# Causal attention begun at its first block, unread TensorE products at four joints, and row maxima split in four operations

## What was changed

- `warm` issues n products of 256 columns whose result nobody reads. It is called ahead of and behind some of the barriers, ahead of the first scores of the banded attention (60), and ahead of turning the routing weights in both mixtures (18).
- In the causal attention, y holds one block instead of all, and normalising and turning are taken apart: the first two groups of h and the first group of y come before the first step, and the others at steps 0, 5 and 9 (normalising) and 3 to 12 (turning) of the loop. The attention keeps its own copies of the means and of one over the deviation.
- The third part of the maxima is written by the subtraction itself, so there are four operations instead of five.

```diff
+    def warm(self, e, bank, n):
+
+        for _ in range(n):
+            e.matmul(self.bank(bank)[:, 0:D], self.ident_b, self.ones.bitcast(BF16), start=True, stop=True)
+
...
+            self.group(e, g, arrives)
+
+    def group(self, e, group, arrives):
+
+        k, s, G = self.kit, self.steps, self.G
+        g, n = group * G, 9 * group + self.tail * max(0, group - 1)
+        if g < NT:
+            for t in range(g, g + G):
+                arrives(e, t)
+                e.bn_stats(k.stats[:, t, :], self.src[:, t, :]).then_inc(s, 1)
+            e.wait_ge(s, n + 4)
+            for t in range(g, g + G):
+                e.bn_aggr(k.moments[:, t, :], k.stats[:, t, :]).then_inc(s, 1)
+            e.wait_ge(s, n + 8)
+            e.tensor_scalar(k.std[:, g:g + G], k.moments[:, g:g + G, 1], EPS_LN, None, ALU.add).then_inc(s, 1)
+            n += 9
+        if g > 0:
+            h = g - G
+            e.wait_ge(self.roots, g // G)
+            e.reciprocal(k.rstd[:, h:h + G], k.std[:, h:h + G]).then_inc(s, 1)
+            n += 1
+            e.wait_ge(s, n)
+            if self.gain != 1.0:
+                e.tensor_scalar(k.rstd[:, h:h + G], k.rstd[:, h:h + G], self.gain, None, ALU.mult).then_inc(s, 1)
...
+            for t in range(h, h + G):
+                e.tensor_scalar(self.dst[:, t % self.dst.shape[1], :], self.src[:, t, :], k.moments[:, t, 0:1],
+                                k.rstd[:, t:t + 1], ALU.subtract, ALU.mult).then_inc(s, 1)
+            n += G
 
     def scalar(self, e):
-        k = self.kit
         for g in range(NT // self.G):
-            part = k.std[:, g * self.G:(g + 1) * self.G]
-            e.wait_ge(self.steps, self.shifted(g))
-            e.activation(part, part, ACT.Sqrt).then_inc(self.roots, 1)
+            self.root(e, g)
+
...
+    def begin(self, e):
         k = self.kit
         e.wait_ge(self.roots, 1)
-        e.reciprocal(k.rstd, k.std).then_inc(self.steps, 1)
+        e.reciprocal(self.rstd, k.std).then_inc(self.steps, 1)
         e.wait_ge(self.steps, 1)
-        for t in range(NT):
-            e.tensor_scalar(self.dst[:, t, :], self.src[:, t, :], k.moments[:, t, 0:1],
-                            k.rstd[:, t:t + 1], ALU.subtract, ALU.mult).then_inc(self.steps, 1)
+
+    def tiles(self, e, tiles):
+        k = self.kit
+        for t in tiles:
+            e.tensor_scalar(self.dst[:, t, :], self.src[:, t, :], self.moments[:, t, 0:1],
+                            self.rstd[:, t:t + 1], ALU.subtract, ALU.mult).then_inc(self.steps, 1)
 
     def scalar(self, e):
...
+        if u == 0 and self.band is not None:
+            self.kit.warm(e, 5, 60)
         if j == 0:
             e.wait_ge(self.stack_sem(t), 12 * DMA * (t // N_STACK + 1))
...
         e.wait_ge(s.max_split, n + 2)
         e.tensor_copy(parts[:, 1, :], tmp).then_inc(s.max_split, 1)
         e.wait_ge(s.max_split, n + 3)
-        e.tensor_tensor(tmp, tmp, parts[:, 1, :], ALU.subtract).then_inc(s.max_split, 1)
-        e.wait_ge(s.max_split, n + 4)
-        e.tensor_copy(parts[:, 2, :], tmp).then_inc(s.max_split, 1)
+        e.tensor_tensor(parts[:, 2, :], tmp, parts[:, 1, :], ALU.subtract).then_inc(s.max_split, 1)
 
     def copy_maxima(self, e, t):
         s, u, i = self.s, self.use["maxima", t, 1], t % 2
...
+        kit.warm(e, 7, 18)
         e.wait_ge(s.route, self.SPLIT)
         for b in range(NT // 8):
...
+Y_NORM = {0: 2, 5: 3, 9: 4}
+Y_TURN = {3: 2, 4: 3, 7: 4, 8: 5, 11: 6, 12: 7}
 
 
 class Stage3:
...
-            self.y = kit.allocator(first)("l3_y", [P, NT, D])
+        self.y = sbuf("l3_y", [P, TPB, D])
         self.v = [sbuf(f"l3_v{i}", [P, TPB, 4 * HD3]) for i in range(2)]
         self.rot = [[sbuf(f"l3_{n}{i}", [P, BANK]) for i in range(2)] for n in "qk"]
         self.swap = [sbuf(f"l3_swapped{i}", [P, BANK]) for i in range(2)]
...
-        self.turned = Turned(kit, self.y, self.yT, self.s.turns, self.s.copies_a, self.s.copies_v,
-                             (cols[:, 0:2], cols[:, 2:4]), pairs=True)
+        self.affine = (cols[:, 0:2], cols[:, 2:4])
         self.STEPS = [(b, h) for b in range(NBLK) for h in range(H3)]
         self.last = last = len(self.STEPS)
         proj = []
...
+    def turn_bank5(self, n):
+        return self.kit.bank(6 + n if n < DC else 5)
+
+    def turn_y(self, e, n):
+        b, c = divmod(n, DC)
+        if n > DC:
+            e.wait_ge(self.s.copies_a, n)
+        for i in range(TPB):
+            t = b * TPB + i
+            if c == 0:
+                self.y_there(e, t)
+            pair = self.turn_bank5(n)[:, i // 2 * 2 * P:(i // 2 + 1) * 2 * P]
+            m = e.transpose(pair.rearrange("p (s i n) -> p i s n", s=2, i=2)[:, i % 2],
+                            self.y[:, i, c * P:(c + 1) * P], self.kit.ident)
+        m.then_inc(self.s.turns, 1)
+
+    def copy_y(self, e, n):
+        b, c = divmod(n, DC)
+        w, shift = self.affine
+        e.wait_ge(self.s.turns, n + 1)
+        e.activation(self.yT[:, c, b * BANK:(b + 1) * BANK], self.turn_bank5(n), ACT.Identity, scale=w[:, c:c + 1],
+                     bias=shift[:, c:c + 1]).then_inc(self.s.copies_a, 1)
+
+
...
+        if h == 0 and i == 0:
+            e.wait_ge(self.s.copies_a, DC * (b + 1))
         self.proj_free(e, self.proj_place["v", m])
         for ch in range(DC):
...
-        self.turned.tensor(e, self.y_there)
-        e.wait_ge(self.s.copies_a, NBLK * DC)
+        for n in range(DC):
+            self.turn_y(e, n)
         for n in range(-2, self.last + 3):
             if 0 <= n < self.last:
                 self.project_tensor(e, n, 0)
                 self.attend_tensor(e, n - 2)
             if 0 <= n - 3 < self.last:
                 self.out_tensor(e, n - 3)
+            if n in Y_TURN:
+                self.turn_y(e, Y_TURN[n])
 
 
 
...
-        self.ln.vector(e, nothing)
-        self.ln1.vector(e, self.h_there)
+        s = self.s
+        self.ln.begin(e)
+        e.tensor_copy(self.ln.moments, self.kit.moments).then_inc(s.kept, 1)
+        e.wait_ge(s.kept, 1)
+        for group in range(2):
+            self.ln.tiles(e, range(TPB * group, TPB * (group + 1)))
+            self.ln1.group(e, group, self.h_there)
         self.wait_tables(e)
-        e.wait_ge(self.s.cols_in, DMA)
+        e.wait_ge(s.cols_in, DMA)
         for n in range(-2, self.last + 3):
+            if n in Y_NORM:
+                group = Y_NORM[n]
+                if group < NBLK:
+                    self.ln.tiles(e, range(TPB * group, TPB * (group + 1)))
+                e.wait_ge(s.turns, DC * (group - 1))
+                self.ln1.group(e, group, self.h_there)
             if 0 <= n < self.last:
                 self.rotate_vector(e, n, 0)
             if 0 <= n - 1 < self.last:
...
-        self.ln1.scalar(e)
+        self.ln1.root(e, 0)
+        self.ln1.root(e, 1)
         e.wait_ge(self.s.cols_in, DMA)
-        self.turned.scalar(e)
+        for n in range(DC):
+            self.copy_y(e, n)
         e.wait_ge(self.s.zeroed, 2)
         for n in range(self.last + 3):
+            if Y_NORM.get(n, NBLK) < NBLK:
+                self.ln1.root(e, Y_NORM[n])
             if n < self.last:
                 self.swap_scalar(e, n, 0)
             if 0 <= n - 2 < self.last:
                 self.exponentials(e, n - 1)
             if 0 <= n - 2 < self.last:
                 self.copy_attended(e, n - 2)
+            if n in Y_TURN:
+                self.copy_y(e, Y_TURN[n])
 
 
 
...
+WARM_BEFORE = {3: (5, 28), 4: (0, 30), 7: (0, 12)}
+WARM_BEHIND = {2: 50, 3: 14, 4: 36, 7: 12}
+
...
                     stage.tensor(e)
                     if n < last:
+                        kit.warm(e, *WARM_BEFORE.get(n, (0, 0)))
                         stage_end(e, kit, n)
+                        kit.warm(e, 7, WARM_BEHIND.get(n, 0))
 
             def vector(e):
                 start.vector(e)
```

More of the change, by code:

```diff
@@ L95, in vector @@
     def vector(self, e, arrives):
[L96 to L111, removed]
+        for g in range(NT // self.G + 1):
+            self.group(e, g, arrives)
@@ L112, in vector @@
                 n += 1
                 e.wait_ge(s, n)
[L114 to L118, removed]
-                    e.tensor_scalar(self.dst[:, t, :], self.src[:, t, :], k.moments[:, t, 0:1],
-                                    k.rstd[:, t:t + 1], ALU.subtract, ALU.mult).then_inc(s, 1)
@@ L121, in vector @@
-                n += G
+            for t in range(h, h + G):
+                e.tensor_scalar(self.dst[:, t % self.dst.shape[1], :], self.src[:, t, :], k.moments[:, t, 0:1],
+                                k.rstd[:, t:t + 1], ALU.subtract, ALU.mult).then_inc(s, 1)
+            n += G
     def scalar(self, e):
-        k = self.kit
         for g in range(NT // self.G):
-            part = k.std[:, g * self.G:(g + 1) * self.G]
-            e.wait_ge(self.steps, self.shifted(g))
-            e.activation(part, part, ACT.Sqrt).then_inc(self.roots, 1)
+            self.root(e, g)
@@ L131, with root @@
```

(31 more changed lines are left out.)

## What the kernel has to compute

```python
x = x + _L0_xattn_ref(_layernorm(x), ctx, ctx, gamma)      # attention over channels
x = x + _L0_ffn_ref(_layernorm(x), ...)
x = x + _L1_xattn_ref(_layernorm(x), ctx, ...)
x = x + _L1_ffn_ref(_layernorm(x), ...)                    # causal attention + mixture of experts
x = x + _L2_xattn_ref(_layernorm(x), ctx, ..., 64)         # banded attention over channels
x = x + _L2_ffn_ref(_layernorm(x), ...)
x = x + _L3_xattn_ref(_layernorm(x), ctx, ctx)
x = x + _L3_ffn_ref(_layernorm(x), ...)                    # mixture of experts

# inside _L1_ffn_ref: 16 heads of 128, sequences of 64
def _attention(h, wq, bq, wk, bk, wv, bv, wo, bo):
    q = (h @ wq + bq).reshape(b, s, H, HD).transpose(0, 2, 1, 3)
    k = (h @ wk + bk).reshape(b, s, H, HD).transpose(0, 2, 1, 3)
    v = (h @ wv + bv).reshape(b, s, H, HD).transpose(0, 2, 1, 3)
    ...
    q = q * cos + _rotate_half(q) * sin
    k = k * cos + _rotate_half(k) * sin
    scores = jnp.einsum('bhqd,bhkd->bhqk', q, k) / math.sqrt(HD)
    scores = jnp.where(causal[None, None], scores, jnp.finfo(jnp.float32).min)
    probs = jax.nn.softmax(scores.astype(jnp.float32), axis=-1)
    out = jnp.einsum('bhqk,bhkd->bhqd', probs, v)
    return out.transpose(0, 2, 1, 3).reshape(b, s, H * HD) @ wo + bo

a = _attention(_layernorm(hidden_states, ln1_w, ln1_b), ...)
h = hidden_states + a
return h + _moe(_layernorm(h, ln2_w, ln2_b), ...)
```

## Baseline

| What | us |
|---|---|
| Median of 3 runs | 2884.96 (2880.96 to 2886.28) |
| The profiled execution, its time and its span | 2885.08, 2882.2 |
| TensorE busy | 2608.2 (90%) |
| VectorE busy | 1970.5 (68%) |
| ScalarE busy | 1506.3 (52%) |
| Mean granted clock, as a share of 2.4 GHz | 0.956 |
| Start of the attention: engines released | about 1237.2 |
| its first projection of TensorE | 1260.74 |
| The last split operation of the maxima (L427), 32 times | 15.3 in all, 0.477 each |
| Router products of the first mixture (L934), 64 | 13.28 |

### One profiled run, no edit

The page is one execution under the profiler, slowest core; times in us unless marked ns, Lnnn a source line. Parts: engine busy times, 40 slices in busy tenths (PEclk is TensorE's granted clock), DMA queues, the critical chain, the costliest instruction groups (busy, mean ns, idle before and its releaser), DMA issues.

```text
span 2882.2 us, 51678 instructions
## 1 busy us (share of the span) xinstructions
PE 2608.2 (90%) x19278; PEld 1555.1 (54%) x19278; DVE 1970.5 (68%) x4229; ACT 1506.3 (52%) x2965; POOL 1197.8 (42%) x1361
## 2 busy tenths in 40 slices
PE   5999898899999999879999999796899955799999
PEld 2555456445555455546666666564666632454557
DVE  8888425899999999765656565455677768753221
ACT  3555412599999999846666666422344436321110
POOL 6220003588888888713323232202677754000000
PEclk9999999899999999989999999898899987889999
DMA  5433100265566656440000000101433310020000
GB/s 126 76 71 65 35 0 20 36 116 113 114 115 111 113 114 114 89 143 1 1 1 1 1 1 1 43 1 26 73 66 61 63 57 1 1 86 0 8 8 15
DMA packets 379355, 150.18 MB, mean 52 GB/s; under 512 B 282881, under 2 KB 371009, under 8 KB 379009
## 3 DMA queue, kind: packets, MB, share of 16 engines
q1 hardware_dynamic: 379104, 146.89, 24.4%
HBM read 57.96 MB, written 15.47 MB: 25 GB/s over the span
## 4 chain that ended last, share of the span: by engine, by line
PE 62%; DVE 23%; ACT 5%; POOL 4%; issue 3%; DMA 3%; SPq 1%; POOLq 0%; DVEq 0%; ACTq 0%
PE psum L1093 11%; DVE l_mx L1663 10%; PE psum L1958 8%; PE psum L1114 7%; PE psum L365 6%; PE psum L2003 4%; PE psum L1950 4%; ACT l_probs_i L1731 3%; PE psum L345 3%; PE psum L326 3%; DVE l_nmax L409 2%; PE psum L1991 2%; PE psum L1535 2%; PE psum L1527 2%; POOL l_probs_t L1843 1%
## 5 line engine op out<-in xcount | busy, mean ns | idle before, releaser
L1663 DVE TENSOR_REDUCE l_mx<-psum 128x1 f32<-128x512 f32 x1024 | 630.4, 674 | 4.0 <-PE psum L1527 3.8
L1731 ACT ACTIVATE l_probs_i<-psum,l_mx,l_sqk 128x1024 uint8<-128x1024 f32 x512 | 611.3, 1200 | 27.6 <-PE psum L1535 25.9
L1843 POOL CAST l_probs_t<-l_probs_x 128x2048 bf16<-128x2048 uint8 x256 | 484.0, 1891 | 29.8 <-DMA l_probs_x<-l_probs_i 15.2
L479 ACT ACTIVATE l_probs<-psum 128x512 f32<-128x512 f32 (+1 forms) x512 | 250.6, 541 | 323.3 <-PE psum L345 323.3
L409 DVE TENSOR_REDUCE l_nmax<-psum 128x2 f32<-128x512 f32 (+1 forms) x512 | 293.5, 614 | 78.0 <-PE psum L329 53.8
L1548 PEld LDWEIGHTS psum<-l_v_nat,l_probs_t 128*128 128x128 bf16 x4096 | 241.8, 97 | 185.8 <-POOL l_probs_t L1843 10.5
L1093 PE MATMUL psum<-l_yT,l_up 128*128 128x512 f32 (+2 forms) x640 | 289.2, 600 | 1.0 <-DVE l_yT L888 1.0
L2109 ACT ACTIVATE l_swapped<-psum,l_cols 64x512 f32<-64x512 f32 x256 | 174.8, 683 | 207.6 <-PE psum L1958 204.4
L1548 PE MATMUL psum<-l_v_nat,l_probs_t 128*128 128x16 bf16 x4096 | 245.0, 170 | 7.2 <-POOL l_probs_t L1843 7.1
L2047 DVE SCALAR_TENSOR_TENSOR l_by_cos<-psum,l_cols,l_rope 128x512 f32<-128x512 f32 x128 | 96.1, 751 | 221.6 <-ACT l_swapped L2109 182.6
L2169 POOL TENSOR_TENSOR l_q<-l_by_cos,l_swapped 128x512 f32<-128x512 f32 x64 | 81.2, 1269 | 315.2 <-DVE l_swapped L2049 315.2
(11 more groups left out here) (358 smaller groups left out, 4852.8 us busy)
## 6 DMA issues: line engine op xcount, KB each, us to landing
l_q_stack<-l_parts_dram SPq DMA_DIRECT2D x192, 64.0 KB
l_k_stack<-l_parts_dram SPq DMA_DIRECT2D x192, 64.0 KB
l_probs_x<-l_probs_i SPq DMA_TRANSPOSE x256, 2.7
l_parts_dram<-l_parts0q SPq DMA_DIRECT2D x16, 192.0 KB
l_parts_dram<-l_parts0k SPq DMA_DIRECT2D x16, 192.0 KB, 2.2
l_parts_dram<-l_parts1q SPq DMA_DIRECT2D x16, 192.0 KB, 5.1
l_parts_dram<-l_parts1k SPq DMA_DIRECT2D x16, 192.0 KB
x_res<-x SPq DMA_DIRECT2D x4, 512.0 KB, 5.6
```

The source lines that it names most:

```text
L479: e.activation(self.probs[m % 6][:, a, :], self.kit.bank(3 + u % 3)[:, 0:2 * w], ACT.Exp).then_inc(s.weights, 1)
L1663: e.tensor_reduce(self.mx[:, n % 4, b:b + 1], self.kit.bank(u % MAX_RING), AX.X, ALU.max).then_inc(s.maximum, 1)
L1731: e.activation(self.probs_i[n % RING][:, half * HALF:(half + 1) * HALF], self.kit.bank(3 + 2 * (u % 2), 2), ACT.Exp, bias=self.mx[:, n % 4 ...
L1843: e.tensor_copy(self.probs_t[n % RING].rearrange("p (c two) n -> p c two n", two=2), pairs).then_inc(s.whole, 1)
```

## Forecast, written ahead of the run

The prediction took the causal attention as bound by TensorE once running and by VectorE at its start. Its terms summed as -2 - 5 - 2.9 + 1.2 = -8.7 us, giving 2876.3 us, with 2870 to 2884 us expected.

## Timing with the edit

Change in run time: -0.53%.

The change makes the kernel faster by about half a per cent. The median of 4 runs is 2868.29 us (2867.94 to 2874.66) against 2885.62 us (2880.96 to 2888.0) for the kernel before, measured again beside it. The ratio is 0.9947, with a 95% interval of 0.9928 to 0.9966, so the gain is about 15 us and between 10 and 21 us. The profiled execution has a span of 2866.6 us, 15.6 us less than the 2882.2 us before.

What follows compares the result with a forecast made beforehand.

Steps and rivals of the forecast that it cites:

- The row maxima: Splitting the maxima in four operations drops one VectorE operation of 0.48 us per tile; -5 us from 14 TensorE waits.
- The start of the causal attention: Causal attention: fewer groups normalised first, so projections start near 1249 instead of 1260.74 us; 10.8 us credited.
- What the loop gives back: Causal attention loop: 24 turns cost 3 to 4.5 us, group at step 5 4 us, at step 9 0.8 us.
- The net of -2 us: Causal attention: credit for the earlier start less what the loop's turns and groups cost, -2 us.
- The last mixture: Unread products fill the 2.0 us wait before the weights are turned, behind which the clock falls; -2.9 us.
- The first mixture: Eighteen unread products overrun a 0.7 us wait before the weights are turned; +1.2 us.
- The banded start: Among the other joints, where the clock falls again in a longer wait behind the unread products; nothing gained.

## Looking back

### Why the prediction was right or wrong

The forecast was 2876.3 us, faster by 8.7 us, with a range of 2870 to 2884 us. The kernel took 2868.29 us, about 15 us faster by the ratio. The direction was right, the gain was larger than forecast, and the median lies 1.7 us under the range. The main cause of the measured gain is the shorter split of the row maxima, four dependent operations of VectorE in place of five: alone it gave a ratio of 0.9957 (0.9939 to 0.9975), about 12 of the 15 us. The causal attention begun at its first block gave 0.9983 alone, and the unread products 1.0005.

**The row maxima: the mis-sized term.** The forecast was -5 us, from 0.4 us at each of 14 waits of TensorE behind the fifth operation (14 times 0.4 is 5.6), which was taken at its mean of 0.48 us. The mechanism was near the truth and the size was too small. The 14 waits lasted 0.8 us in the mean, and half of each was credited; with the shorter split alone, the 10.0 us of them in the banded attention became 0.9 us. That stage became 8.10 us shorter, all other work in it unchanged. Its fifteen spacings between tiles went from 286.1 to 277.2 us, 0.59 us each. The mean of 0.48 us mixed two stages: in the banded attention the fifth operation took 0.658 us in the mean of 16, and in a stretch of the first attention 0.308 us. And it counted in nearly each of the 16 tiles there. In the first attention, where TensorE was busy 213.03 of 216 us, no gain is shown: single traces of that stage took 323.9 to 327.4 us where the split had five dependent operations and 323.1 to 325.0 us elsewhere, so up to about 2 us may lie there. The timed ratio of the split alone allows 7 to 18 us; the 8.1 us are what the traces place in the banded attention, and where the rest of the 12 us lies stays open.

**What the operation held up.** The forecast read the wait as one of the turning for its operand. It is more than that: with the turning released after four operations, but a fifth, dependent operation of the same size still ahead of VectorE's next row maximum, the kernel took 2882.77 us, a ratio of 0.9999. The whole gain was gone. So what counts is when VectorE begins the next row maximum, because TensorE's next scores need the buffer that it frees. A wait row names only the first of the two things that TensorE would have waited for.

**The start of the causal attention: -10.8 us of credit.** The first projection did come 11.3 us earlier within its stage: it stood 23.5 us behind the barrier ahead of the stage (1237.2 us) before, and 12.2 us behind it (1237.7 us) after. But by the key projection of the second step only 5.6 us of that were left (38.1 us became 32.5 us). VectorE turned to the next group before the first rotation. TensorE waited 3.14 us for it, and the granted clock fell to 0.50 in that wait: the next four value matmuls took 3.78 us instead of 1.98 us, and the next four query matmuls 3.16 instead of 1.88 us.

**What the loop gives back.** The forecast took 3 to 4.5 us for the transposes, 4 us for the group at step 5 and 0.8 us for that at step 9. Measured by the spacing of the key projections, which is 8.80 us when nothing is added, the six steps with transposes each took 9.24 us, 0.44 us more, or 2.6 us in all. The step with the group at step 5 took 10.11 us, 1.31 us more, and the group at step 9 cost nothing. VectorE had more slack than was assumed. The net of -2 us was measured as -2.56 us, and the same -2.56 us came with this part of the change alone. That the net came out so near was luck: too much credit at the start (10.8 us for 5.6 us) and too much charge in the loop (8 to 9 us for about 4 us) nearly cancelled. And about 1 us of the 2.56 us arose in the last steps, which the forecast did not price; there the granted clock was 0.80 to 0.87 in the kernel before and 1.00 after.

**The last mixture: -2.9 us.** The forecast counted on the unread products to prevent a fall of the clock to 0.54 behind a wait of TensorE. It read that fall from one execution and took it as one that comes each time; this step was wrong. Of the six traces of kernels without these products, the fall came in two: in the kernel before, whose stage took 332.6 us, and in the whole change without the products, where the clock fell to 0.50 and the stage took 331.1 us. In the four others the clock stayed at 1.00 at this place, and the stage took 327.9 to 328.5 us. TensorE's wait was 2.0 and 1.9 us in the two with the fall, and 0.5 to 1.7 us in the four without. So the stage took some 3 to 5 us longer in the traces with the fall. With the products no fall came here in two traces (328.5 us with the products alone, 330.0 us with the whole change), which is too few to say that they prevent it, and in the median time they brought nothing that can be measured. The Trainium skill says on the page "TensorE: Matmul & The Clock Gate", in the section "What's actually happening", that the number of slow matmuls at a kernel's start is run-variable. The start is not looked at here; in the middle of the kernel the traces show the like, the same code at 0.50 in some executions and at 1.00 in others.

**The first mixture: +1.2 us.** That stage took 152.9 us with the products alone and 152.1 us with the whole change, and 151.1 to 152.9 us in the six traces without products. A cost is neither shown nor excluded.

**The banded start.** The forecast held that elsewhere the clock falls again in a longer wait, and that nothing is gained. With the products alone the banded attention was 1.54 us shorter, and with the whole change 1.43 us shorter than with all of it but the products. From 20 to 40 us behind the stage's square root the granted clock was 0.93 with the products alone, and 0.66 in the kernel before. This is not seen in the total, where the products alone gave 1.0005 (0.9995 to 1.0015).

### What to carry to other kernels

- A mean over a helper that two stages share can hide the stage that matters. Price an operation by its duration in the stretch where it is waited for.
- When TensorE waits for VectorE at one place, look at what VectorE does next and who waits for that. To prove which of two waits pays, put an operation of the same size behind the first. Check in the trace that it took the same time: one that did not wait for its predecessor moved the next operation by 0.09 us, where the old one moved it by 0.69 us.
- One profile of a stretch with a fallen clock is no evidence that it falls each time, and one profile without a fall is none that it never does: here it fell in two of six. Look at the same stretch in the profiles of several kernels that leave that stage alone, before paying for unread products.

### What the hardware showed unexpectedly

Small operations of VectorE ended together with GpSimd's. In the timeline of the kernel before, the casts and the subtraction of 32 elements took 0.51, 0.57 and 0.67 us while GpSimd masked the probabilities, and each ended within about 0.1 us of a mask operation's end (2109.42, 2110.02 and 2110.72 us). One subtraction that started at the same time as a mask took 0.19 us. In a stretch of the first attention, where GpSimd was busy 34.57 of 216 us, the same five operations took 0.19 to 0.31 us in the mean. The Trainium skill says on the page "SBUF — State Buffer", in the section "SBUF: two separate sides", that a VectorE operation in a mode that uses two ports, or one with two SBUF inputs beside a GpSimd operation that reads SBUF, shares one pair of ports with GpSimd, and that the second to start is blocked until the first ends. The ends of these operations agree with that, and so does an added cast of the same shape that waited for nothing: it started 0.10 us before the next mask and took 0.17 us. No run here moved the masks away, so this reason for the long fifth operation is argued from the times and not shown.

The unread products held the granted clock at 1.00 until 1247 us. After TensorE had been idle for 3.57 us before the transposes, had turned, and had been idle for 1.23 us more, the first projections ran at 0.50 all the same. Their first eight matmuls took 6.37 us, and 6.33 us in the kernel that has this start without the products. So here the filling did not help the work behind the gaps.
